# Routing in four groups, the second shared down product behind the routed loop, and another order at the second entry: a two-layer gated cross-attention kernel

## The diff under test

Routing goes in four groups of two tiles. The first group's transpose, logits, picks and ranks are put into the last pair of the first attention; on POOL the row scalings and the two rstd steps are woven between the first four scatters. `shared_down(1)` and its `shared_out(1)` move behind the routed loop. In the loop ACT, and no longer DVE, copies the results to `ys`, three tiles behind, and the down products keep that distance to the end. In the bridge the values' two halves alternate with the LoRA product, and 29 `keep_warm` products become 17. DVE puts each `normalise` between the two statistics steps of the next piece; ACT does all of piece 2 ahead of the second attention. In the second attention the transposes of the last two pieces go to the first pair, their query product to the second, `q_evac(1, 2, 2)` to the third, and three `keep_warm` products go.

```diff
-GROUPS = [(0, 4), (4, 6), (6, 8)]
+GROUPS = ((0, 2), (2, 4), (4, 6), (6, 8))
-        LG_BANK = (2, 5, 2)
+        LG_BANK = (1, 2, 5, 2)
@@ POOL @@
-            rstd_of(1, 2)
-            w = slice(*GROUPS[0])
-            pool.wait_ge(s_score, 1)
-            pool.tensor_tensor(xs[:, w, 0:D], xn[:, w, :], last_bcast(score[:, w], D), ALU.mult).then_inc(s_xs0, 1)
...
-            for i in range(*GROUPS[0]):
-                if i == 1:
-                    rstd_of(1, 3)
-                scatter(i)
-            for g in range(1, len(GROUPS)):
+            scale_rows(0)
...
+            scatter(0)
+            rstd_of(1, 2)
+            scatter(1)
+            scale_rows(1)
+            pool.wait_ge(s_xs0, 2)
+            pool.wait_ge(s_slot, 2)
+            scatter(2)
+            rstd_of(1, 3)
+            scatter(3)
+            for g in range(2, len(GROUPS)):
                 pool.wait_ge(s_slot, g + 1)
-                pool.wait_ge(s_xs, g)
+                pool.wait_ge(s_xs, g - 1)
                 for i in range(*GROUPS[g]):
                     scatter(i)
@@ ACT, attention @@
+                    if n == 1 and layer == 1:
+                        xnT_evac_half(2, 1)
...
                     if n == 0 and layer == 1:
                         q_evac(1)
+                        normalise(2, 3)
...
-                    if n == 2 and layer == 1:
-                        xnT_evac_half(2, 1)
-                    if n == 1:
-                        normalise(2 * layer, 2)
+                    if n == 1 and layer == 0:
+                        normalise(0, 2)
+                    if (layer, n) == (0, PAIRS - 1):
+                        xnT_evac(q, 0)
...
                 pt_evac(layer, PAIRS - 1, 1)
                 if layer == 0:
-                    xnT_evac_half(q, 0)
+                    score_tanh(0)
+                    xnT_evac(q, 1)
                     oT_evac_last(0)
-                    score_tanh(0)
+                    score_tanh(1)
...
@@ ACT, routed loop and second entry @@
-            for j in range(SLOT_TILES + 1):
+            for j in range(SLOT_TILES + 3):
...
+                if j >= 3:
+                    w = j - 3
+                    act.wait_ge(s_y, w + 1)
+                    act.activation(ys[:, w, :], bank[6 + w % 2][:, 0:D], ACT.Copy).then_inc(s_ys, 1)
...
-            for a in (0, 1):
-                normalise(2, a)
-                if a == 1:
-                    act.wait_ge(s_rh, SLOT_TILES)
-                    for n in range(POURED):
-                        score_evac(1, n)
-                xnT_evac(2, a)
-                if a == 0:
-                    q_evac(0)
+            normalise(2, 0)
+            xnT_evac(2, 0)
+            normalise(2, 1)
+            q_evac(0)
+            normalise(2, 2)
+            act.wait_ge(s_rh, SLOT_TILES)
+            for n in range(POURED):
+                score_evac(1, n)
+            xnT_evac(2, 1)
@@ DVE @@
-                    if n == 3:
+                    if n == 3 - layer:
                         q_evac(layer, 2, 2)
...
+                    if n == 0 and layer == 1:
+                        mean_rstd(2, 3)
...
+                if layer == 0:
+                    pick(0)
+                    sum_groups(1)
                 norm(layer, 6)
                 if layer == 1:
                     mean_rstd(q, 1)
+                else:
+                    place(0)
                 norm(layer, 7)
                 add_out(layer, 2)
                 out_stats(layer, 2)
                 if layer == 0:
-                    pick(0)
+                    pick(1)
                     mean_rstd(q, 2)
-                    sum_groups(1)
-                    place(0)
+                    sum_groups(2)
                     add_out(0, 3)
+                    place(1)
                     out_stats(0, 3)
...
-            for c in range(CH):
-                shared_out(c)
+            shared_out(0)
...
+            shared_out(1)
...
-            for a in (0, 1):
-                residual2(a)
-            normalise(2, 0)
-            residual2(2)
-            normalise(2, 1)
+            residual2(0)
+            residual2(1, lambda: normalise(2, 0))
+            residual2(2, lambda: normalise(2, 1))
             residual2(3)
+            mean_rstd(2, 2)
@@ PE, attention @@
+                    if (layer, n) == (0, PAIRS - 1):
+                        xn_transpose(q, 0)
+                    if n >= 1:
+                        transposes(layer, n - 1, 1)
+                    if n == 1 and layer == 1:
+                        q_proj(1, 2, 2)
+                    if n >= 0:
+                        transposes(layer, n, 0)
+                    if n == 0 and layer == 1:
                         xn_transpose(2, 2)
                         xn_transpose(2, 3)
...
-                    if n == 0 and layer == 1:
-                        keep_warm(AV_BANK[0], 3)
...
+                    if (layer, n) == (0, PAIRS - 1):
+                        logits(0)
                     if n == PAIRS - 1:
                         transposes(layer, n, 1)
...
+                if layer == 0:
+                    ranks(0)
                 values(layer, PAIRS - 1)
                 out_proj(layer, 5)
-                xn_transpose(q, 0)
+                if layer == 1:
+                    xn_transpose(q, 0)
                 xn_transpose(q, 1)
-                keep_warm(1, 2)
+                if layer == 1:
+                    keep_warm(1, 2)
...
@@ PE, loop and bridge @@
             attention(0, shared_up)
             pe.wait_ge(s_te, 1)
-            shared_down(1)
...
-                if 3 <= j < SLOT_TILES:
+                if j >= 3:
                     routed_down(j - 3)
-                if j >= SLOT_TILES - 1:
-                    routed_down(j - 2)
+            shared_down(1)
+            v_proj(1, 0)
             pe.wait_ge(s_shr, CH)
-            keep_warm(5, 2)
-            for c in range(CH):
-                v_proj(1, c)
-                keep_warm(5, 4)
             pe.wait_ge(d_lora, 16)
             mm(bank[4][:, :], lor[:, 0:D], lor[:, D:D + F1]).then_inc(s_wl, 1)
+            keep_warm(5, 4)
+            v_proj(1, 1)
+            keep_warm(5, 4)
             pe.wait_ge(s_ys, SLOT_TILES)
-            keep_warm(6, 8)
+            keep_warm(6, 3)
...
-            keep_warm(6, 4)
-            pe.wait_ge(s_res, RES_X2 + 1)
-            keep_warm(6, 5)
+            keep_warm(6, 3)
             pe.wait_ge(s_pow, stat_count(2, 0))
-            keep_warm(6, 2)
+            keep_warm(6, 3)
             xn_transpose(2, 0)
```

More of the change, by code:

```diff
@@ L493, in xnT_evac @@
                 act.wait_ge(s_xT, PIECES * q + a + 1)
-                act.activation(xnT[:, cols(a, TPP * P)], bank[XT_BANK[q][a]][:, 0:TPP * P], ACT.Copy).then_inc(s_xnT, 1)
+                o = TPP * P if (q, a) == (1, 1) else 0
+                act.activation(xnT[:, cols(a, TPP * P)], bank[XT_BANK[q][a]][:, o:o + TPP * P], ACT.Copy).then_inc(s_xnT, 1)
             def xnT_evac_half(q, c):
@@ L623, in attention @@
                     pt_evac(layer, n, 0)
-                    if n == 1:
-                        normalise(2 * layer, 3)
+                    if n == 1 and layer == 0:
+                        normalise(0, 3)
                     if n >= 3 and n % TPP:
@@ L726, in link, with stats @@
                 dve.wait_ge(v_chain, links[0])
-            def stats(q, a):
+            def stats(q, a, between=None):
                 w = range(a * TPP, (a + 1) * TPP)
@@ L733, in stats @@
                 link(ins)
+                if between:
+                    between()
                 for i in w:
@@ L1038, in _ @@
                     mix_weights()
-                if j >= 2 and j != SLOT_TILES - 1:
-                    routed_rows(j - 2)
+            shared_out(1)
             dve.wait_ge(d_low, 32 * TOPK * FB1)
@@ L1045, in _, with residual2 @@
             dve.tensor_tensor(weff, bank[4][:, :], wf1[:, 0:F1], ALU.add).then_inc(s_we, 1)
-            def residual2(a):
+            def residual2(a, between=None):
                 dve.wait_ge(d_yg[a], 16 if a else 32)
@@ L1237, in attention @@
                             v_proj(0, 1)
-                    if n == 2 and layer == 1:
+                    if n == 2 and layer == 0:
+                        q_proj(0, 2, 2)
+                    if n >= 4 and n % TPP == 0:
+                        out_proj(layer, n - 3)
+                    if (layer, n) == (0, PAIRS - 1):
[7 more added lines that the diff above has]
+                    if n == 0 and layer == 1:
                         xn_transpose(2, 2)
                         xn_transpose(2, 3)
-                    if n == 2 and layer == 0:
-                        q_proj(0, 2, 2)
-                    if n == 0 and layer == 1:
-                        keep_warm(AV_BANK[0], 3)
-                    if n >= 4 and n % TPP == 0:
-                        out_proj(layer, n - 3)
-                    if n >= 1:
```

(25 more changed lines are left out.)

58 lines of the change are left out of this document (27 added, 31 removed).

## The computation

```python
x = x + tanh(g_xattn[0]) * mha(layernorm(x), ctx, ctx)              # 16 heads of 8
h = layernorm(x)
top_id, score = argmax(h @ gate_w.T), sigmoid(max(h @ gate_w.T))    # 8 experts, one per row
ffn = swiglu(h, shared) + sum_e swiglu(where(top_id == e, h * score, 0), expert[e])
x = x + tanh(g_ffn[0]) * ffn
x = x + tanh(g_xattn[1]) * mha(layernorm(x), ctx, ctx, bias, mask)  # 16 heads of 8
h = layernorm(x)
x = x + tanh(g_ffn[1]) * sum_k v_k * (relu(h @ wi.T + lora_k(h)) @ wo.T)   # two LoRA weights
```

## Baseline

| what | us |
|---|---|
| median of 3 timed runs | 164.35 (164.25 to 164.44) |
| the profiled execution | 164.05 |
| its span, first to last instruction | 162.1 |
| PE busy | 146.2 |
| DVE busy | 113.3 |
| ACT busy | 89.5 |
| POOL busy | 80.4 |

### Profiler output for the unedited kernel

How to read it: one execution, slowest core, us unless ns; L and a number is a source line. 1 busy time by engine, 2 the same in 40 slices (tenths; PEclk the granted TensorE clock), 3 DMA queues, 4 the chain that set the end, 5 groups by cost and what they waited for, 6 DMA issues and landing times.

```text
span 162.1 us, 4288 instructions
## 1 busy us (share of the span) xinstructions
PE 146.2 (90%) x1569; PEld 99.5 (61%) x1569; DVE 113.3 (70%) x325; ACT 89.5 (55%) x194; POOL 80.4 (50%) x98
## 2 busy tenths in 40 slices
PE   7679899998998997899997999799899889989993
PEld 2146457776854465899996645236577667434792
DVE  0489988899378895496775159489499995638471
ACT  3178978887455350344441331569577597668420
POOL 7296974681546779017766605177576631110000
DMA  4999999985411113545410040000000000000013
GB/s 133 297 418 407 295 275 274 272 178 128 84 16 27 52 50 83 129 83 100 92 37 15 4 129 0 0 2 4 0 4 2 4 0 4 0 0 0 0 39 91
DMA packets 21077, 15.11 MB, mean 93 GB/s; under 512 B 4773, under 2 KB 19623, under 8 KB 20802
## 3 DMA queue, kind: packets, MB, share of 16 engines
q1 hardware_dynamic: 19746, 13.26, 31.9%
q0 software_dynamic: 736, 1.07, 2.2%
q10 hardware_dynamic: 576, 0.53, 1.0%
HBM read 7.87 MB, written 6.91 MB: 91 GB/s over the span
## 4 chain that ended last, share of the span: by engine, by line
PE 54%; DVE 18%; ACT 13%; issue 9%; DMA 3%; POOL 1%; POOLq 0%; SPq 0%; DVEq 0%; ACTq 0%
PE bank L1084 24%; PE pair L1084 22%; PE bank L1177 4%; DMA xr<-x_in 3%; ACT big L590 3%; ACT Pe L585 2%; DVE Sa L797 2%; DVE Sa L774 2%; ACT xn L488 2%; DVE big L978 1%; POOL rstd L339 1%; DVE st L732 1%; PE bank L1134 1%; DVE Sx L956 1%; ACT Vx L522 1%
## 5 line engine op out<-in xcount | busy, mean ns | idle before, releaser
L365 POOL TENSOR_TENSOR Sx<-Sa,mx 128x512 f32<-128x512 f32 x21 | 22.0, 1048 | 15.8 <-ACT Pe L585 7.1
L339 POOL TENSOR_TENSOR rstd<-ve,nhalf 128x2 f32<-128x2 f32 x16 | 11.6, 724 | 26.9 <-DVE ve L738 26.7
L585 ACT ACTIVATE Pe<-Sx 128x512 f32<-128x512 f32 x32 | 19.7, 631 | 2.7 <-POOL Sx L365 1.8
L447 POOL DMA_INDIRECT routed_rows<-big x15 | 14.7, 980 | 12.7 <-DVE big L1021 8.1
L590 ACT ACTIVATE big<-bank 128x512 f32<-128x512 f32 x32 | 18.1, 595 | 4.7 <-PE bank L1177 4.6
L1177 PE MATMUL bank<-cst,Pe 128*128 128x128 f32 x128 | 18.5, 280 | 1.4 <-ACT Pe L585 1.2
L1177 PEld LDWEIGHTS bank<-cst,Pe 128*128 128x128 f32 x128 | 13.9, 140 | 6.9 <-ACT Pe L585 3.7
L1084 PEld LDWEIGHTS bank<-Vx,big 128*64 128x64 f32 x448 | 14.2, 138 | 5.3 <-ACT big L590 5.3
L1084 PE MATMUL bank<-Vx,big 128*64 128x18 f32 x448 | 15.6, 212 | 1.8 <-ACT big L590 1.7
L488 ACT ACTIVATE xn<-xr,nmr,rstd 128x128 f32<-128x128 f32 x22 | 9.9, 486 | 7.3 <-DVE nmr L744 7.1
L1084 PE MATMUL pair<-Kx,QT 32*64 32x256 f32 x256 | 12.6, 399 | 0.8 <-DVE Sa L797 0.6
(11 more groups left out here) (178 smaller groups left out, 314.6 us busy)
## 6 DMA issues: line engine op xcount, KB each, us to landing
sorted_rows<-empty SPq DMA_DIRECT2D x1, 4752.0 KB, 27.5
wgu<-rgu SPq DMA_DIRECT2D x1, 2048.0 KB, 14.1
wdn<-rdn SPq DMA_DIRECT2D x1, 1024.0 KB, 16.2
big<-sorted_rows SPq DMA_DIRECT2D x15, 66.0 KB, 2.0
ctxT<-ctx_in SPq DMA_DIRECT2D x2, 256.0 KB, 4.5
xr<-x_in SPq DMA_DIRECT2D x2, 256.0 KB, 5.9
wf<-ffn SPq DMA_DIRECT2D x1, 512.0 KB, 5.8
Kx<-KT SPq DMA_DIRECT2D x16, 32.0 KB
```

Of the source, the lines that this page charges most:

```text
L339: pool.tensor_tensor(rstd[:, w], ve[:, w], nhalf[:, w], ALU.pow).then_inc(s_pow, 1)
L365: pool.tensor_tensor(Sx[:, hh, :].rearrange("p (h k) -> p h k", h=HH), Sa[:, (2, n % 2)[hh], :].rearrange("p (h k) -> p h k", h=HH), last_ ...
L447: pool.indirect_dma_start(out=y_dram, out_offset=bass.IndirectOffsetOnAxis(ap=XS.bitcast(U32)[:, j, D:D + 1], axis=0), in_=ys[:, j, :], in ...
L585: act.activation(Pe[:, u % 3, :], Sx[:, hh, :], ACT.Exp).then_inc(s_exp, 1)
```

## Measured

Run time went down by 2.8%.

The changed kernel takes 160.29 us (median of four executions, 158.88 to 161.81); the kernel before took 164.39 us beside it (164.25 to 164.76). The ratio is 0.9719, 95% interval 0.9647 to 0.979. The forecast was 160.35 us. The profiled execution took 160.68 us with a span of 158.9. Ratios, here and in the table of experiments, leave out executions over 1.5% slower than the fastest of their kernel; medians are of all.

The account below looks back on a forecast made before the run. TensorE held 54% of the span, but four places were taken to set the end: loop start, loop end, bridge, second attention. -0.8 - 0.55 - 0.75 - 1.9 = -4.0 us from 164.35 gave 160.35 us, range 159.0 to 162.8.

Parts of the forecast that it names:

- A: Start of the routed loop: earlier scatters and shared_down(1) moved away start it earlier, -0.8 us, bounds 0 and -1.3.
- B: Inside and end of the routed loop: pitch stays 1.45 us, last down product starts earlier, -0.55 us, bounds -0.2 and -0.6.
- C: Bridge to the second attention: shared_down(1) added, twelve warming products fewer on PE's late queue, -0.75 us.
- D: Second attention: DVE loses its 2.35 us stall, transposes and query product come earlier, -1.9 us, bounds -0.75 and -2.35.
- The chain: Way into the routed loop: last scatter at 59.1, rows 4.3 us later, loop starting at 63.4 plus a semaphore.
- the loop doesn't start earlier: Rival at the routed loop's start: the late tail and POOL's mixed queue eat A's gain; 161.15 us, 17%.
- its own sign: Start of the routed loop: the prediction would be wrong if the scatters end after 59.5.
- The clock's fall: Rival ahead of the routed loop: PE's clock falls while it idles, half of 3.6 us lost; 162.15 us, 10%.
- the removed pair of warming products: First attention's tail: with half of the transposes gone it gives some 0.3 us back against a 0.5 us delay.
- The slower rival: Routed loop: ACT becomes the pitch, fifteen tiles cost 4.5 us; 164.85 us, 6%.
- the new wait: Second attention: DVE gets one new wait of about 0.4 us for q_proj.
- that rival: Second attention stays PE's: transposes wait for ACT's normalise(2,3), only the warming is won; 161.5 us, 13%.

Follow-up runs that it names:

- the changed one with the pair: Two warming products put back into the tail of the first attention, against the changed kernel: 159.31 us, ratio 0.965 to the kernel before.
- three groups: Changed kernel with two warming products back in the first attention's tail, routing groups and tail order as before: 159.67 us, ratio 0.9724 to the kernel before.
- those with the loop's products: The runs "cover for the loop's start" and "the thinner bridge", both with added warming products at the routed loop: 159.46 and 158.52 us.
- the thinner bridge: Seven warming products taken out of the bridge, against the kernel of "cover for the loop's start": 158.52 us, ratio 0.9654 to the kernel before.
- the experiment with part D alone: Kernel before with only the new order of second entry and second attention: 162.53 us, ratio 0.9833 to the kernel before.
- cover for the loop's start: Five more warming products ahead of the routed loop, two before the second tile's wait, against "the changed one with the pair": 159.46 us, ratio 0.9706 to the kernel before.

## Looking back

### Why the prediction was right

The prediction was right in time, direction and range, but that the time came within 0.1 us of the forecast was luck: the sum of -4.0 us was right only because its errors cancel. The two executions of the unedited changed kernel that held the clock, 158.88 and 158.73, lie just under the range's lower end of 159.0. Each part with the clock held (the kernel before against the changed one with the pair), and in the profile of the changed kernel:

| part, between which starts | forecast | clock held | changed |
|---|---|---|---|
| A: up to the first gate/up product | -0.8 | -0.80 | +0.64 |
| B: from it to the last down product | -0.55 | -0.60 | -0.59 |
| C: to the second entry's transpose | -0.75 | -1.01 | -1.01 |
| D: to DVE's add of the fifth pair | -1.9 | -2.25 | -2.26 |
| sum | -4.0 | -4.66 | -3.22 |

**A. With the clock held the size was right, its reason in part wrong.** The chain held: last scatter 58.76 (forecast 59.1), the first rows 4.28 us behind it (4.3), so that the first transpose came 1.32 us earlier (63.04 for 64.36), and not 0.8. The step that failed is the last: I took the first transpose for the loop's start. The first gate/up product also stands behind the second tile's transpose, and the second tile's rows came 1.05 us behind the first's, 0.66 with three groups; that took 0.52 of the 1.32 back. Before, neither transpose waited for its rows behind shared_down(1). So most of the gain is the moved product, 0.62, which I had put at 0.55; the four groups, for which 0.25 were left, gave 0.18 in this profile and 0.5 to 0.6 in two others (those with the loop's products). The rival "the loop doesn't start earlier" is out as long as the clock holds. In the changed kernel's own profile A fails by its own sign: the last scatter starts at 60.56, later than 59.5.

**The clock's fall, put at 10%, came in eight of ten executions of the changed kernel.** I named one place, the loop's start, and argued from PE's waits there. The risk that the forecast named was real and its reach too short: the change takes cover away at a second place, and I booked that pair as a gain ("the removed pair of warming products ... give some 0.3 back"). It cost 65.70 - 64.26 = 1.44 us at the first gate/up product, by the difference of the two profiles; the rival's price was 1.8. The evidence on both sides was poor: one wait of 0.96 us behind which the clock held says little about another place, and the granted clock over the first 4 us, in which the nine warming products took 0.40 us each, reads 1.00 in that trace, so that what slowed them isn't shown. The Trainium skill (TensorE: Matmul & The Clock Gate, "HAM oscillation — how this bites in real kernels") puts the falls of its own example down to waits for DMAs between bursts of products, longer ones than any here. The second profile of the unedited changed kernel agrees in kind, with its waits of 1.45 and 0.74 us for sorted rows; its first doesn't, with PE waiting 0.53 us for DVE; and the kernel with the pair waited 1.59 and 0.73 us for DMAs without a fall.

**B held**: the same pitch, a single down product ahead of the last gate/up product, ACT's copy inside its idle time. The slower rival is out: ACT still waits 0.56 us ahead of the tanh. No run has B by itself; it is read from the rows.

**C was mis-sized by three small terms.** From each start to that of the next item, the 29 warming products took 6.77 us and the 17 left take 3.98, so twelve fewer gave 2.79 us, where I had 2.7. shared_down(1) takes 88.52 + 0.54 = 89.06 to 90.94, 1.88, where I had 1.96. And the item behind the last down product follows it by 0.54 us for 0.64. That is -2.79 + 1.88 - 0.10 = -1.01. The data was early, as forecast, by 1.3 us (98.74 for 100.06); the thinner bridge shows that part of this margin could be taken, 0.75 us of it, and what comes next. No run has C by itself.

**D was mis-sized by the new wait.** DVE was the bound, as forecast; the new wait is 0.23 and not 0.4, and 0.14 more went with the rest. PE's second pair didn't stay the bound: that rival is out, by the experiment with part D alone.

With the clock held the changed kernel's best spans are 156.9 us, the kernel before's 161.9. So the change is worth about 5 us (4.66 in the profile of the table), of which the falls that come without the pair take 1 to 2 back in most executions.

### What to carry to other kernels

Filler products on PE are part of the schedule: before one is booked as time saved, look up what PE waits for around it, and read the granted clock by windows after, since a PE at half pace looks fully busy. One profile is too few for that: here the place of the fall changed from one execution to the next. When a long item ahead of a loop is moved away, follow the second and third transfer of the loop too, not only the first; they can be what it hid. An edit that removes a stall on the bounding engine can be priced by that stall; one that brings forward the start of a chain is worth only what its last member gains.

### What was not expected of the hardware

The granted clock fell to 0.50 for stretches of 3.4 us (46.9 to 50.3; 64.3 to 67.7), of 6.8 us (one profile) and of 10.2 us (from 134.1), those of the changed kernel behind waits of PE of 0.53 us, or of 1.45 and 0.74. The place varies between executions of the same kernel, and the same waits also stood without a fall behind them (0.53 in the second profile of that kernel; 1.59 and 0.73 with the pair). Mean clocks under 0.97, which a fall of the long kind gives, occur in the kernel before and in five of the nine others, and such executions take some 4 us more; what brings these falls is open. And of two loads issued one behind the other on SP's queue the second came 1.05 us behind the first in one profile, 0.66 in another, and at most 0.80 in two more, which did not wait for it (cover for the loop's start, thinner bridge).
